# An attention and mixture-of-experts layer on eight cores: x's first half in two sets, small products in the output banks, the first tile's mix ahead, new orders

## Chip, cores and metric

One Trainium2 chip, eight cores, each with its own share of the output; the metric is the device time of the slowest core in microseconds (us), the median of the runs. TensorE is PE, VectorE is DVE, ScalarE is ACT, GpSimd is POOL, SyncE is SP.

## What is computed

x is 2 x 1024 x 128. With mod = silu(c) @ wmod, cut into sa, ca, ga, sb, cb, gb, the layer computes

```python
h = layernorm(x) * (1 + ca) + sa
x = x + ga * attention(h, Wq, Wkv, Wo)      # 16 query heads of 64, one key/value head, rotary, causal
h = layernorm(x) * (1 + cb) + sb
x = x + gb * moe(h)                         # softmax router over 8 experts, top 2, y_e = h @ W_e.T + b_e
```

ga and gb are first held away from zero (size at least 0.25). Everything is float32; where a matmul has to be quick, a value is cut into a high and a low float32r part.

## The kernel before

A core has 32 rows out of each of the 8 blocks of 128 rows of one batch, 256 queries for 16 heads, and all 1024 keys. Its 256 rows make two tiles u of 128. Every engine runs a list of stages written out by hand (`ORDERS`), in that order; `name/i/j@n` on PE also names which of four PSUM buffers X0 to X3 (`BUFFERS`) it fills. X0 and X1 are two banks wide (scores, experts), X2 and X3 one. A buffer is filled again only once its last reader has signalled (`take`, L395; `wait_taken`). Two more banks, O0 and O1, hold the sums of the products with the values, for even and odd j.

The stages, with the lines of the profile:

- Head. `stats` (DVE, L760), `rstd` (POOL, L972), `normed` (ACT, L629), `xT` (PE, L494), `hT` (ACT, L637) norm and turn the rows, in three sets: 0 and 1 are blocks 0 to 3 and 4 to 7 of the keys, 2 is the core's own rows. `q` and `kv` (PE, L517 and L502) project; `qrope`, `qadd`, `krope`, `kadd` rotate; `qT`, `kT` turn (PE, L524 and L510); `qhigh`, `khigh` (ACT), `qlow`, `klow` (DVE, L843 and L822) and `vhigh`, `vlow` cut in two parts. Group 1 of the keys and tile 1 of the queries are rotated by POOL from copies in SBUF (`kvraw`, `qraw`).
- Modulation. `mod/0` (sa, ca) and `mod/1` (L467, the other four) are products of 128 columns of wmod with silu(c), into an X buffer. `gates` (PE L487, ACT L644) spreads ga and gb over the partitions. `picks` (POOL, L988) and `shifts` (PE L479, DVE L794) work out what sb adds to the experts' biases and to the router's logits. `scale/0` and `scale/1` (POOL, L1041) multiply Wo and the experts' weights by the gates; `means` (L799, L700) adds a column to Wo.
- Middle. For each block row j: `scores/j/m` (PE L403, width (j+1) x 128, high and low keys, a mask at the end), `max` (DVE L748), `exp` (ACT L607, with its sum), `recip` (DVE L852), `norm` (POOL L1034: P times 1/sum). Then for each key block kb of j: `turn/j/kb` (PE L532, four transposes), `split` (ACT L677, the high part), `plow` (DVE L858, the low part), `pv/j/kb` (PE L436, two products with the values). A block in `SPLIT_BY_POOL` is copied whole by ACT and split by POOL (`psplit`, L1027); one in `UNSPLIT` is copied whole and multiplied in float32, once. `o/j` (ACT L687, DVE L864) takes the sums out of O. A ring of 4 holds the parts. Scores wider than a bank were cut at 512.
- Tail. `wo/u` (PE L541, DVE L874: centred residual and its statistics), `res/u` (DVE L888: the residual itself), `rstd2` (POOL), `norm2T` (PE L553), `h2T`, `router` (PE L557), `top` (DVE L896, ACT L703), `weights` (DVE L914), `expert/u` (PE L575, 4 x 2 products of 512 columns; ACT L707 takes the last `ACT_EXPERTS[u]` experts), `combT`, `bias/u` (PE L565: biases and ACT's experts), `mix/u` (DVE L922: the other experts, then the sum with bias/u), and the store by SP (L388).

`warm/n/k` (L462) on PE are k products of ones that no one reads. All loads but one are issued by SP in the order of `DMAS`.

## Time and profile before

| | us |
|---|---|
| median of 3 runs | 100.23 (99.83 to 101.82) |
| profiled execution, its own time | 100.09 |
| its span on the slowest core (core 3) | 98.3 |
| spans of the eight cores | 97.1 to 98.3 |

Times in the rows are us from the start of the span. A timeline row gives start, duration, engine, line, operation, written and read tiles and the count of instructions merged. A matmul's duration holds its way through the array, so a stream goes at the distance of the starts, not at the durations. PEld is the load of the stationary operand, which runs beside PE.

### The profile page before, as it was taken

How to read it: one execution, taken by the hardware profiler on the slowest of the kernel's cores; microseconds unless marked ns; L12 is line 12 of the kernel's file. 1: busy time of each engine (PE TensorE's matmuls, PEld its weight loads, DVE VectorE, ACT ScalarE, POOL GpSimd, SP SyncE). 2: the span in 40 equal slices, each digit the busy share in tenths (PEclk: the TensorE clock that was granted, in tenths of full speed). 3: DMA queues.
4: the chain of work that ended last, by engine and by line, in shares of the span. 5: the costliest groups of instructions: out<-in, count | busy, mean ns of one | idle time of the engine just before them, and what ended most of it. 6: DMA issues, size and time to landing. Idle time of an engine off the chain costs nothing.

```text
span 98.3 us, 1733 instructions; the slowest of 8 cores (97.1 to 98.3 us)
## 1 busy us (share of the span) xinstructions
...
## 2 busy tenths in 40 slices
...
DMA packets 2473, 3.49 MB, mean 36 GB/s; under 512 B 408, under 2 KB 1568, under 8 KB 2464
## 3 DMA queue, kind: packets, MB, share of 16 engines
...
q14 instruction: 5, 0.04, 0.1%
q10 hardware_dynamic: 144, 0.00, 0.1%
...
## 4 chain that ended last, share of the span: by engine, by line
PE 63%; DVE 15%; ACT 14%; issue 4%; POOL 1%; DVEq 0%; ACTq 0%; POOLq 0%
PE X L538 13%; PE X L423 12%; PE X L466 9%; PE O L453 8%; PE O L458 8%; ACT P L615 6%; DVE q_parts L849 3%; ACT q_parts L676 2%; PE X L573 2%; PE X L484 2%; PE X L550 2%; PE X L580 2%; ACT P_high L684 2%; DVE q_sin L836 1%; DVE q_rows L842 1%
## 5 line engine op out<-in xcount | busy, mean ns | idle before, releaser
L1039 POOL TENSOR_TENSOR P<-P,recips 128x1024 f32<-128x1024 f32 (+4 forms) x23 | 34.6, 1520 | 1.6 <-DVE recips L857 1.6
L615 ACT ACTIVATE P<-X,max_neg 128x128 f32<-128x128 f32 (+7 forms) x32 | 23.7, 747 | 2.5 <-DVE max_neg L748 2.1
L748 DVE TENSOR_REDUCE max_neg<-X 128x1 f32<-128x640 f32 (+7 forms) x23 | 22.7, 985 | 1.1 <-PE X L428 0.8
L862 DVE TENSOR_TENSOR P_low<-X,P_high 128x512 fp32r<-128x512 f32 x28 | 18.8, 684 | 3.8 <-ACT P_high L684 3.5
L538 PE MATMUL X<-ident_sb,P 128*128 128x128 f32 x144 | 20.4, 274 | 0.1
L684 ACT CAST P_high<-X 128x512 fp32r<-128x512 f32 x28 | 15.9, 589 | 4.9 <-PE X L538 4.2
L538 PEld LDWEIGHTS X<-ident_sb,P 128*128 128x128 f32 x144 | 16.4, 140 | 3.6 <-DVE P_low L862 1.3
L466 PE MATMUL X<-ones_r 128*128 128x512 f32 x37 | 14.0, 507 | 2.7 <-POOL ones_r L1055 1.3
L453 PE MATMUL O<-P_high,values 128*128 128x512 f32 x35 | 15.8, 451 | 0.0
L423 PE MATMUL X<-k_high,q_parts 128*128 128x512 f32 (+3 forms) x48 | 14.9, 370 | 0.2
L458 PE MATMUL O<-P_low,values 128*128 128x512 f32 x35 | 14.0, 401 | 0.0
L423 PE MATMUL X<-k_low,q_parts 128*128 128x512 f32 (+3 forms) x48 | 13.7, 345 | 0.0
L466 PEld LDWEIGHTS X<-ones_r 128*128 128x128 f32 x37 | 8.1, 234 | 5.5 <-issue 2.7
L423 PEld LDWEIGHTS X<-k_high,q_parts 128*128 128x128 f32 x48 | 8.1, 189 | 3.1 <-issue 1.1
L976 POOL TENSOR_TENSOR rstd<-var_eps,minus_half 128x4 f32<-128x4 f32 (+1 forms) x3 | 2.7, 910 | 9.8 <-DVE var_eps L771 9.8
L1033 POOL TENSOR_TENSOR P_low<-P_whole,P_high 128x512 fp32r<-128x512 f32 x7 | 9.0, 1285 | 0.6
L423 PEld LDWEIGHTS X<-k_low,q_parts 128*128 128x128 f32 x48 | 8.4, 189 | 0.9
L872 DVE TENSOR_TENSOR oT<-O,o_low 64x256 f32<-64x256 f32 (+1 forms) x18 | 6.9, 382 | 1.4 <-ACT o_low L693 1.2
L458 PEld LDWEIGHTS O<-P_low,values 128*128 128x128 f32 x35 | 6.7, 191 | 0.7 <-POOL P_low L1033 0.3
L453 PEld LDWEIGHTS O<-P_high,values 128*128 128x128 f32 x35 | 6.6, 189 | 0.5
L615 ACT ACTIVATION_READ_ACCUMULATOR P<-X,max_neg 128x1 f32 x32 | 6.5, 203 | 0.0
L849 DVE TENSOR_TENSOR q_parts<-X,q_parts 64x512 fp32r<-64x512 f32 x8 | 5.5, 689 | 0.5 <-ACT q_parts L676 0.3
...
## 6 DMA issues: line engine op xcount, KB each, us to landing
...
wo_raw<-wo_dram SPq DMA_DIRECT2D x1, 512.0 KB, 8.7
we_raw<-expert_w_dram SPq DMA_DIRECT2D x1, 512.0 KB, 9.5
...
```

What stands on the lines that cost most here:

```text
L423: nc.tensor.matmul(to[:, c0:c1], stationary, moving, start=banks[n] not in banks[:n], stop=(c1 != (j + 1) * T and (j + 1) * T > BANK and b ...
L453: nc.tensor.matmul(o[:], both, P_high[n % RING][:], start=(kb == 0), stop=False)
L458: nc.tensor.matmul(o[:], both, P_low[n % RING][:], start=False, stop=(kb == j)).then_inc(products, 1)
L466: nc.tensor.matmul(to[:, 0:BANK], ones_r[:, 0:T], ones_r[:], start=True, stop=True)
L538: last = nc.tensor.transpose(to[:, quad * T:(quad + 1) * T], P[:, PLACE[j] % WHOLE, quad, kb * T:(kb + 1) * T], ident_sb[:])
L615: last = nc.scalar.activation(P[:, at, quad, 0:width], from_[:, base:base + width], ACT.Exp, bias=max_neg[:, at, quad:quad + 1], accum_out ...
L684: nc.scalar.copy(P_high[n % RING][:], from_[:, 0:COLS]).then_inc(probs_high, 1)
L748: nc.vector.tensor_reduce(to, chunks, AX.X, ALU.max, negate=True).then_inc(max_ready, 1)
L849: last = nc.vector.tensor_tensor(head_columns(u, h, e)[others], turned_heads(from_, rows), head_columns(u, h, e)[rows], ALU.subtract)
L862: nc.vector.tensor_tensor(P_low[n % RING][:], X[AT[turned][0]][:, 0:COLS], P_high[n % RING][:], ALU.subtract)\
L1033: nc.gpsimd.tensor_tensor(P_low[n % RING][:], P_whole[n % RING][:], P_high[n % RING][:], ALU.subtract).then_inc(pool_low, 1)
L1039: nc.gpsimd.tensor_tensor(P[:, at, q0:q1, 0:width], P[:, at, q0:q1, 0:width], recips[:, at, q0:q1].unsqueeze(2).to_broadcast([T, q1 - q0, ...
```

## The change

- x's first half comes in two DMAs and is normed in two sets: `SETS` are blocks 0-1, 2-3, 4-7 and the own rows, all in one tensor. `xT`, `hT`, `stats`, `rstd`, `normed` run per set; `kv` waits for each set where it needs it.
- `mod/1` goes into O0 and the shift products into O1; the first product with the values in each bank waits for their readers. `picks` is one copy on ACT onto the diagonal of a tensor that POOL has zeroed.
- Scores of width 640 are cut in two of 320, each in its bank; maximum and exponential read both banks with one pattern.
- `UNSPLIT` and `SPLIT_BY_POOL` are new: POOL splits 4 blocks and not 7, two are multiplied whole and not one, DVE makes 30 low parts and not 28.
- ACT takes two experts of each tile and not 4 and 3; DVE takes six of each.
- The choice of the two experts is one comparison and a sum in place of three small instructions.
- The last sum of `mix` is a stage of its own, `fin`. On DVE `mix/0` stands ahead of `wo/1` (the second residual), `fin/0` behind `h2T/1`, `res/1` behind the weights. On PE `expert/0` stands ahead of `wo/1`, `norm2T/0` and `router/0` inside block row 7, `bias/0` ahead of `router/1`.
- New orders on all engines: mod/1 and the shift products ahead of kT/0, kv/1 behind scores/0/1, gates behind scores/7/2 and not in the head, scores further ahead of the products with the values; `scale/0` on POOL behind norm/6/0 and not before norm/2/0.

The core of the diff (of the orders, the parts that the text speaks of):

```diff
-UNSPLIT = {(2, 0)}
-SPLIT_BY_POOL = {(2, 1), (3, 3), (4, 3), (6, 1), (6, 6), (7, 2), (7, 4)}
+UNSPLIT = {(1, 0), (1, 1)}
+SPLIT_BY_POOL = {(2, 0), (3, 0), (3, 3), (4, 4)}
...
-OWN_ROWS = 2
-
-ACT_EXPERTS = {0: 4, 1: 3}
+SETS = [(0, 2), (2, 4), (4, 8), (8, 10)]
+OWN_ROWS = len(SETS) - 1
+ROWS = BLOCKS + TILES
+
+ACT_EXPERTS = {0: 2, 1: 2}
 
...
-        warm/0/10@3 mod/0@0 warm/1/5@3 xT/2@0 warm/2/4@3 q/0/0@1 q/1/0@3 warm/3/1@2 q/0/1@2 warm/4/1@0 xT/0@0
-        qT/0/0@1 q/1/1@3 kv/0@0 warm/5/8@3 xT/1@2 kT/0@3 warm/6/1@1 qT/0/1@1 kv/1@2 scores/0/0@0 mod/1@3
-        scores/0/1@1 qT/1/0@2 scores/1/0@0 gates@3 scores/2/0@1 shifts@3 scores/2/1@0 kT/1@2 scores/3/0@1 turn/0/0@3
...
-        pv/6/5 turn/7/2@3 pv/6/6 turn/7/3@2 turn/7/4@0 pv/7/0 turn/7/5@1 turn/7/6@3 pv/7/1 pv/7/2 norm2T/0@2 pv/7/3
-        turn/7/7@0 pv/7/4 pv/7/5 pv/7/6 pv/7/7 router/0@0 warm/7/3@3 wo/1@1 expert/0@0 norm2T/1@2 combT/0@3
-        warm/8/1@1 router/1@2 expert/1@1 bias/0@3 combT/1@2 warm/9/3@2 bias/1@2""",
+        warm/0/10@3 mod/0@0 warm/1/5@3 xT/3@2 warm/2/4@3 q/0/0@0 q/1/0@3 q/0/1@2 xT/0@1 xT/1@3 q/1/1@0 qT/0/0@1
+        kv/0@3 mod/1 qT/0/1@2 shifts kT/0@0 warm/3/2@1 xT/2@1 qT/1/0@2 scores/0/0@0 scores/0/1@1 kv/1@3 scores/1/0@0
+        qT/1/1@3 scores/2/0@1 warm/4/5@2 kT/1@2 warm/5/1@3 scores/2/1@0 turn/0/0@3 scores/3/0@1 warm/6/1@3
+        turn/1/0@3 scores/3/1@0 pv/0/0 turn/1/1@3 scores/4/0@1 pv/1/0 turn/2/0@2 scores/4/1@0 scores/4/2@1 pv/1/1
...
+        scores/7/1@0 pv/4/0 pv/4/1 scores/7/2@1 gates@2 turn/5/0@3 scores/7/3@0 pv/4/2 turn/5/1@2 turn/5/2@1
+        turn/5/3@3 pv/4/3 pv/4/4 pv/5/0 pv/5/1 wo/0@2 turn/5/4@0 pv/5/2 turn/5/5@3 pv/5/3 turn/6/0@2 turn/6/1@1
+        pv/5/4 turn/6/2@3 pv/5/5 pv/6/0 turn/6/3@0 turn/6/4@2 turn/6/5@1 pv/6/1 pv/6/2 turn/6/6@0 pv/6/3 pv/6/4
...
+        turn/7/0@1 turn/7/1@2 pv/6/5 turn/7/2@0 pv/6/6 turn/7/3@3 norm2T/0@2 pv/7/0 turn/7/4@0 pv/7/1 router/0@2
+        pv/7/2 turn/7/5@3 turn/7/6@1 turn/7/7@2 pv/7/3 pv/7/4 pv/7/5 pv/7/6 pv/7/7 expert/0@0 wo/1@2 combT/0@3
+        warm/7/2@1 norm2T/1@1 bias/0@3 router/1@1 expert/1@0 combT/1@1 warm/8/4@3 bias/1@1""",
...
-        silu normed/2 hT/2 normed/0 mask qraw/1/0 hT/0 qhigh/0/0 qraw/1/1 normed/1 vhigh/0 hT/1 khigh/0 qhigh/0/1
-        kvraw/1 exp/0/0 exp/0/1 qhigh/1/0 gates exp/1/0 exp/2/0 khigh/1 exp/2/1 split/0/0 split/1/0 exp/3/0
+        silu normed/3 hT/3 normed/0 normed/1 qraw/1/0 hT/0 hT/1 mask qhigh/0/0 qraw/1/1 picks qhigh/0/1 normed/2
+        khigh/0 vhigh/0 hT/2 qhigh/1/0 exp/0/0 exp/0/1 kvraw/1 vhigh/1 qhigh/1/1 exp/1/0 exp/2/0 khigh/1 split/0/0
+        exp/2/1 split/1/0 exp/3/0 o/0 exp/3/1 exp/4/0 split/1/1 split/2/0 exp/4/1 exp/4/2 split/2/1 o/1 exp/4/3
...
+        exp/6/1 split/4/1 exp/6/2 split/4/2 exp/6/3 o/3 split/4/3 exp/7/0 split/4/4 exp/7/1 gates split/5/0 exp/7/2
+        split/5/1 exp/7/3 means split/5/2 o/4 split/5/3 split/5/4 split/5/5 split/6/0 split/6/1 split/6/2 o/5
...
-        stats/2 silu mod/0 ident stats/0 qrope/0/0 qadd/0/0 stats/1 qrope/0/1 krope/0 qadd/0/1 kadd/0 qlow/0/0
-        vlow/0 klow/0 qlow/0/1 max/0/0 recip/0/0 max/0/1 mod/1 recip/0/1 max/1/0 max/2/0 qlow/1/0 shifts recip/1/0
...
-        plow/7/3 o/6 plow/7/5 plow/7/6 plow/7/7 o/7/0 o/7/1 top/0 weights/0 wo/1 res/1 h2T/1 top/1 weights/1 mix/0
-        mix/1""",
+        ident stats/3 silu stats/0 mod/0 stats/1 qrope/0/0 qadd/0/0 qrope/0/1 stats/2 qadd/0/1 krope/0 kadd/0
+        qlow/0/0 qlow/0/1 klow/0 shifts vlow/0 max/0/0 max/0/1 qlow/1/0 recip/0/0 recip/0/1 max/1/0 qlow/1/1 max/2/0
+        mod/1 recip/1/0 recip/2/0 max/2/1 plow/0/0 max/3/0 klow/1 recip/2/1 max/3/1 recip/3/0 max/4/0 o/0 recip/3/1
...
+        plow/7/2 o/6 plow/7/3 plow/7/4 top/0 plow/7/5 plow/7/6 plow/7/7 weights/0 o/7/0 o/7/1 mix/0 wo/1 h2T/1 fin/0
+        top/1 weights/1 res/1 mix/1 fin/1""",
...
-        consts rstd/2 rstd/0 rstd/1 qrope/1/0 qrope/1/1 norm/0/0 picks krope/1 norm/0/1 centre norm/1/0 scale/0
-        norm/2/0 norm/2/1 norm/3/0 norm/3/1 psplit/2/1 norm/4/0 norm/4/1 norm/4/2 norm/4/3 psplit/3/3 norm/5/0
-        norm/5/1 norm/5/2 norm/5/3 vlow/1 psplit/4/3 norm/6/0 norm/6/1 norm/6/2 norm/6/3 norm/7/0 norm/7/1 norm/7/2
-        psplit/6/1 norm/7/3 rstd2/0 psplit/6/6 psplit/7/2 psplit/7/4 scale/1 rstd2/1""",
+        consts rstd/3 centre rstd/0 rstd/1 qrope/1/0 rstd/2 qrope/1/1 krope/1 vlow/1 norm/0/0 norm/0/1 norm/1/0
+        norm/2/0 norm/2/1 norm/3/0 norm/3/1 psplit/2/0 norm/4/0 norm/4/1 psplit/3/0 norm/4/2 norm/4/3 norm/5/0
+        norm/5/1 psplit/3/3 norm/5/2 norm/5/3 norm/6/0 psplit/4/4 scale/0 norm/6/1 norm/6/2 norm/6/3 norm/7/0
+        norm/7/1 norm/7/2 norm/7/3 rstd2/0 scale/1 rstd2/1""",
...
+def cuts(j):
+
+    width = (j + 1) * T
+    cut = width if width <= BANK else width // 2 if width == BANK + T else BANK
+    return [(0, cut), (cut, width)][:1 + (width > BANK)]
+
+
+def in_banks(scores, j):
+
+    cut, width = cuts(j)[0][1], (j + 1) * T
+    if cut == BANK:
+        return scores[:, 0:width].unsqueeze(1)
+    return scores.rearrange("p (b c) -> p b c", b=2)[:, :, 0:cut]
+
...
+                elif kb == 0:
+                    pe.wait_ge([gate_cols_ready, shifts_taken][PLACE[j]], 1)
...
+                        to, filled = O[0], mod_full
...
+                    pe.wait_ge(loaded["small"], 16)
...
+                        nc.tensor.matmul(O[1][0:EXPERTS, 0:DIM], shift_picks[:, e, :], we_raw[:, e, :], start=(e == 0), stop=(e == EXPERTS - 1))
+                    nc.tensor.matmul(O[1][:, DIM:DIM + EXPERTS], shift_picks[:, 0, 0:1].to_broadcast([DIM, T]), gate_sb, start=True, stop=True)\
+                        .then_inc(shifts_full, 1)
...
+                        for s, (first, _) in enumerate(SETS):
+                            if first == g * SLOTS + i:
+                                wait_taken(pe, ("xT", s))
...
+                elif name == "picks":
+                    act.wait_ge(consts_ready, 1)
+                    act.wait_ge(mod_full, 1)
+                    diagonals = shift_picks[:].rearrange("p e m -> p (e m)")[:, 0:EXPERTS * EXPERTS:EXPERTS + 1]
+                    nc.scalar.copy(diagonals, O[0][:, SB:SB + 1].to_broadcast([DIM, EXPERTS])).then_inc(shifts_ready, 1)
...
+                    nc.vector.tensor_tensor(chosen[:], expert_iota[:].unsqueeze(1).to_broadcast([T, TOPK, EXPERTS]),
+                                            top_idx[:, 0:TOPK].unsqueeze(2).to_broadcast([T, TOPK, EXPERTS]), ALU.is_equal).then_inc(chosen_ready, 1)
...
+                    nc.vector.reciprocal(e_rec[:], e_sum[:])
+                    dve.wait_ge(chosen_ready, u + 1)
+                    link(nc.vector.tensor_tensor(both[:], chosen[:, 0], chosen[:, 1], ALU.add))
...
+                elif name == "fin":
+
+                    u = stage[1]
+                    here = EXPERTS - ACT_EXPERTS[u]
+                    if here:
+                        dve.wait_ge(even_done[u], (here + 1) // 2 + (here >= 2))
```

## Rows read from the trace of the kernel before

**Rows 1.** The page, its first line.
```profile
span 98.3 us, 1733 instructions; the slowest of 8 cores (97.1 to 98.3 us)
```

**Rows 2.** Middle: stretch, length, busy us of PE, PEld, DVE, ACT, POOL; PEclk, DMA.
```profile
20.20:43.60 23.40, 23.00 (x154) 18.80 (x154) 20.97 (x43) 20.84 (x58) 21.91 (x21) 1.00 0.01 2
43.60:60.00 16.40, 16.32 (x102) 13.88 (x100) 15.09 (x31) 14.76 (x30) 15.52 (x14) 1.00 0.00 1
60.00:84.00 24.00, 24.00 (x154) 20.06 (x152) 18.67 (x36) 17.28 (x33) 21.97 (x18) 1.00 0.00 1
```

**Rows 3.** Timeline of the head: start, duration, engine, line, operation, tiles, count.
```profile
17.80 0.60 PE L515 MATMUL X<-ident_sb,k_rows 128*128 128x128 f32 x4
...
19.29 0.69 DVE L826 TENSOR_TENSOR k_low<-X,k_high 128x512 fp32r<-128x512 f32 x1 [0.26 <-ACT k_high L664]
...
20.28 0.31 PE L423 MATMUL X<-k_high,q_parts 128*128 128x128 f32 x1
...
20.28 1.39 DVE L849 TENSOR_TENSOR q_parts<-X,q_parts 64x512 fp32r<-64x512 f32 x2 [0.30 <-ACT q_parts L676]
...
20.81 0.98 PEld L476 LDWEIGHTS X<-silu,wmod_sb 128*128 128x128 f32 x8
...
25.95 0.47 ACT L615 ACTIVATE P<-X,max_neg 128x256 f32<-128x256 f32 x1
...
26.08 1.91 PE L484 MATMUL X<-we_raw,shift_picks 128*8 128x128 f32 x16 [0.16 <-ACT gates L646]
```

**Rows 4.** SP's issue of we, and its time from issue to landing.
```profile
6.83 0.58 SPq L381 DMA_DIRECT2D we_raw<-expert_w_dram  x1
...
we_raw<-expert_w_dram SPq DMA_DIRECT2D x1, 512.0 KB, 9.5
```

**Rows 5.** Timeline of PE and DVE in the middle.
```profile
38.74 1.02 PE L447 MATMUL O<-P_whole,values 128*128 128x512 f32 x2
...
42.07 0.51 PE L423 MATMUL X<-k_low,q_parts 128*128 128x512 f32 x2
...
42.41 0.27 PE L428 MATMUL X<-mask_rows,mask_pick 128*128 128x128 f32 x1
...
61.72 1.27 DVE L862 TENSOR_TENSOR P_low<-X,P_high 128x512 fp32r<-128x512 f32 x2
```

**Rows 6.** Timeline of POOL.
```profile
28.88 1.89 POOL L1039 TENSOR_TENSOR P<-P,recips 128x1024 f32<-128x1024 f32 x1 [0.36 <-DVE recips L857]
...
30.73 2.39 POOL L1045 TENSOR_TENSOR wo_g<-wo_raw,gates 128x1024 f32<-128x1024 f32 x1
...
42.11 3.67 POOL L1039 TENSOR_TENSOR P<-P,recips 128x640 f32<-128x640 f32 x3
...
72.08 1.89 POOL L1039 TENSOR_TENSOR P<-P,recips 128x1024 f32<-128x1024 f32 x1
```

**Rows 7.** Timeline of PE, the turn of the last block row.
```profile
75.25 1.04 PE L538 MATMUL X<-ident_sb,P 128*128 128x128 f32 x8
```

**Rows 8.** Timeline from the last product with the values to the end.
```profile
83.61 0.39 PE L458 MATMUL O<-P_low,values 128*128 128x512 f32 x1
...
86.97 1.88 PE L580 MATMUL X<-we_g,h2T 128*128 128x512 f32 x4
...
87.80 0.35 DVE L882 SCALAR_TENSOR_TENSOR x_centred<-X,x_centred 128x128 f32<-128x128 f32 x1
...
89.89 0.23 DVE L902 SCALAR_TENSOR_TENSOR logits<-X,rstd,logit_shift 128x8 f32<-128x8 f32 x1 [0.54 <-PE X L560]
...
91.88 0.23 DVE L921 TENSOR_SCALAR comb_rstd<-comb,rstd 128x8 f32<-128x8 f32 x1
...
92.02 0.34 DVE L936 SCALAR_TENSOR_TENSOR out_sb<-X,comb_rstd,x_own 128x128 f32<-128x128 f32 x1
...
93.77 0.34 DVE L936 SCALAR_TENSOR_TENSOR out_sb<-X,comb_rstd,x_own 128x128 f32<-128x128 f32 x1
...
96.03 0.29 DVE L952 TENSOR_TENSOR out_sb<-out_sb,X 128x128 f32<-128x128 f32 x1 [0.56 <-PE X L573]
```

More of the change, by code:

```diff
@@ L94 @@
-    ("sp", "we"), ("sp", "eb")]
+    ("act", "c"), ("sp", "xo"), ("sp", "wm0"), ("sp", "x0"), ("sp", "x1"), ("sp", "wq0"), ("sp", "rope_q"), ("sp",
+    "wkv"), ("sp", "rope_k0"), ("sp", "wq1"), ("sp", "small"), ("sp", "x2"), ("sp", "rope_k1"), ("sp", "mod1"),
+    ("sp", "wo"), ("sp", "we"), ("sp", "eb")]
 BUFFERS = 4
@@ L283, in build @@
         y_odd = sb("y_odd", [T, DIM])
-        y_act = sb("y_act", [T, TILES, max(1, *ACT_EXPERTS.values()), DIM])
+        y_act = [sb(f"y_act{u}", [T, max(1, ACT_EXPERTS[u]), DIM]) for u in range(TILES)]
         X = [ctx.enter_context(nc.psum_tensor(f"X{i}", [T, 2 * BANK if i < 2 else BANK], f32)) for i in range(BUFFERS)]
@@ L380, in start_dma @@
+                "small": lambda: (small_sb[:], dram["small"]),
+                "mod1": lambda: (wmod_sb[:], dram["mod1"]),
+                "wo": lambda: (wo_raw[:], dram["wo"].rearrange("p (h d) -> p h d", d=DIM)),
+                "we": lambda: (we_raw[:], dram["we"].rearrange("p (e d) -> p e d", d=DIM)),
+                "eb": lambda: (eb_sb[:], dram["eb"]),
             }[name]()
@@ L498, in stage_ @@
                     to, filled = take(stage)
-                    for i in range(TILES if s == OWN_ROWS else SLOTS):
-                        last = nc.tensor.transpose(to[:, i * T:(i + 1) * T], normed[:, s, i, :], ident_sb[:])
+                    for i, b in enumerate(range(*SETS[s])):
+                        last = nc.tensor.transpose(to[:, i * T:(i + 1) * T], normed[:, b, :], ident_sb[:])
                     last.then_inc(filled, 1)
@@ L631, in stage_ @@
                     act.wait_ge(shift_ready[s], 1)
-                    for i in range(TILES if s == OWN_ROWS else SLOTS):
-                        from_ = x_own[:, i, :] if s == OWN_ROWS else x_sb[:, s * SLOTS + i, :]
-                        last = nc.scalar.activation(normed[:, s, i, :], from_, ACT.Identity,
-                                                    bias=shift[:, s, i:i + 1], scale=rstd[:, s, i:i + 1])
+                    for b in range(*SETS[s]):
+                        last = nc.scalar.activation(normed[:, b, :], x_sb[:, b, :], ACT.Identity, bias=shift[:, b:b + 1], scale=rstd[:, b:b + 1])
                     last.then_inc(normed_ready[s], 1)
```

240 lines of the change are left out of this document (98 added, 142 removed).

## The prediction

> **What bounds the kernel now.** First the page: the span is 98.3 us [rows 1]. Its profiled execution took 100.09, so 1.79 us lie around the span; the median of the runs shown is 100.23, 0.14 above it. Second, the busy time by stretch [rows 2]: the middle, from the first scores to the last product with the values, has PE busy all the time (23.00 of 23.40, 16.32 of 16.40, 24.00 of 24.00 us), but DVE with 20.97 of 23.40 and 15.09 of 16.40, ACT, and POOL with 21.97 of 24.00 are close behind. The granted clock is 1.00 throughout, so it enters no term. Third, the timeline gives three stages. Head: the first scores start at 20.28 [rows 3]. Middle: 20.28 to 83.84 (the last pass starts at 83.61 and takes 0.23, as far as such passes lie apart) [rows 8]. Tail: 83.84 to the last sum at 96.03 + 0.29 = 96.32, then about 2.0 us for the store [rows 8]. In the tail DVE is the thread: x_centred of the second tile starts at 87.80, its logits at 89.89, its weights at 91.88, and only then the mix of the first tile at 92.02 and of the second at 93.77 [rows 8]. I call the end of the middle T: 83.84 before.
>
> **Head: the first scores, +0.4 us, hidden again.** x's first half in two DMAs adds one issue on SP's queue, about half a us for all behind it: wq, ropes, x's second half, mod1, wo, we, eb. Those are mostly limited by the transfers themselves, so we land as before near 6.83 + 9.5 = 16.3 [rows 4], or up to 0.5 later. DVE gets four more small instructions (stats in two sets) and ACT one more hT, in time they spend waiting for transfers and PE. PE now does mod/1 (0.98) and the shift products (1.9, with the two for the logits 2.1) [rows 3] ahead of kT/0, where eight fillers ran. The added wait: shifts stands on PE until we has landed and ACT has copied the picks; behind it stand kT/0, xT/2, qT/1/0 and the scores. 16.4 + 2.1 = 18.5, so kT/0 comes at about 18.6 against 17.80 [rows 3]. What hides it is DVE: after kadd it now does both halves of qlow (1.39 each [rows 3], from about 17.2) before klow, so klow runs from 19.95 against 19.29, and the scores start at 20.7 against 20.28: +0.4. If we is half a us later, about 0.4 more shows. The earlier gain is mostly not seen either: ACT now has kvraw/1, vhigh/1 and qhigh/1/1 ahead of exp/1/0, so by my walk exp/1/0 starts where it did (25.95) [rows 3]. ACT's picks (one copy of 8 columns) takes 0.2, and POOL loses its two, 0.7.
>
> **Middle, by PE's own work.** Removed after the first scores: mod/1 0.98 and the shift products 2.1 [rows 3]. The 640-wide rows in cuts of 320: now a 512 and a 128 lie 0.34 apart (42.07 to 42.41) [rows 5], and two of 320 cost, by columns from the 0.23 of 512, 0.29; 8 pairs save 0.4. Bounds: 0 (a 320 costs as much as half of a pair) and 0.8 (if the 0.11 of the short one fell away). The Trainium skill's "TensorE: Matmul & The Clock Gate", section "Back-to-back issue gap", gives about 81 ns for 128 columns and 131 ns for 512 in a stream; by it both cuts would cost about 0.21 and the edit would bring nothing, a total 0.4 us higher. The rows here show 0.34 for the pair, so this trace does not agree with the page, and I keep the row. Added: kv/1 now behind scores/0/1, eight products like mod/1's, 0.9; the router's product 0.2; one more unsplit product, which takes 1.02 [rows 5] where a split pair takes 0.47: +0.55. Sum -0.98 - 2.1 - 0.4 + 0.9 + 0.2 + 0.55 = -1.8. The seven fillers of the new order in this stretch (7 x 0.23 = 1.6) stand where PE waits anyway; without that cover they cost 1.6. T by PE = 83.84 + 0.4 - 1.8 = 82.4.
>
> **Middle, by POOL.** POOL now splits 4 instead of 7 blocks, but in the part that decides, from norm/4/0 to norm/7/3, it has three as before. There it loses vlow/1 (0.7) and gains scale/0 (2.34, from 30.73 to 33.07) [rows 6]: 42.11 to 72.08 + 1.89 is 31.9, so 33.5. Ahead of it, from norm/1/0 (28.88) to norm/4/0 (42.11) it took 13.2, now 13.2 - 2.34 = 10.9, and norm/1/0 starts as before, since kvraw/1, krope/1 and vlow/1 come first (picks, centre and krope/1 stood ahead of it before). That makes 28.9 + 10.9 + 33.5 = 73.3, plus about 1.0, as psplit/3/0 must wait for exp/5/0 on ACT: 74.3. From turn/7/0 to the end PE took 83.84 - 75.25 = 8.6 [rows 7, 8], now 8.8: T by POOL = 83.1. There is one wait more: scale/0 needs gates, which PE now makes only after scores/7/2 and ACT evicts behind exp/7/1, and norm/6/1 to norm/7/3 are queued behind it on POOL. By my walk that costs 0 to 0.8: T up to 83.9. PE's count and POOL's lie 1.5 us apart and both must be met; some of POOL's waits will be shorter than my walk has them, so I take a little under POOL's low end: **T = 83.05, -0.8**. DVE is the third: it takes over splits at 0.61 to 0.68 each (two in 1.27) [rows 5]: 30 instead of 28, +1.3, four of them after 65 us, where it has 5 us idle in 24 [rows 2]; mod/1 and means only move. Between the scores of j=5 and the last max it has some 17 us of work beside PE's 16.2, so it can cost up to 1, and nothing is gained from it. shifts on DVE (0.4) stands before max/0/0, while that waits for the scores. The waits of pv/0/0 and pv/1/0 for the O banks end near 29 us, four us ahead.
>
> **Tail, 12.48 us from T before (96.32 - 83.84).** Taken off DVE's chain: the first tile's mix and last sum, 93.77 - 92.02 = 1.75 [rows 8]; it now runs in the time in which PE does expert/0 (1.88) [rows 8] and then wo/1. expert/0 ahead of wo/1 makes wo/1 end at T + 3.6, not T + 3.0; DVE's mix/0 (six experts, about 2.0) ends at T + 3.8, so x_centred starts there, against 87.80 - 83.84 = 3.96: -0.1. Without this cover the mix would cost its 2.0 again. The wait of the last sum for the biased product (about 0.56 before 96.03) goes, as ACT mixes two and not three experts of tile 1: -0.5; the sixth expert on DVE costs +0.27. In the router chain, logits to weights, 91.88 - 89.89 = 1.99, three small instructions become one and a sum of eight: -0.4 (bounds 0 and -0.5). res/1 moves from before h2T/1 to before mix/1: 0. bias/0 (0.95) and fin/0 (0.3) now stand before router/1 on PE and logits on DVE: PE ends norm2T/1 at T + 4.75, bias/0 at 5.7, router/1 at 5.95: +0.45. Sum -0.1 - 1.75 - 0.5 + 0.27 - 0.4 + 0.45 = **-2.0**, bounds -2.6 and -1.3. What is late next is DVE alone: mix/1 with its last sum, no PE wait.
>
> **Total.** 100.09 - 0.8 - 2.0 = 97.3 us; against the median, 2.9% less.
>
> **The rivals.**
> B, the middle is free: the POOL and DVE waits do not bind, idle time in the first 20 us of the middle shrinks by 0.5 below PE's count, T = 81.9; 100.09 - 1.95 - 2.0 = 96.1. For it: scores of j=4 come earlier on ACT, since qhigh/1/1 and one o are out of their way. Against it: [rows 2], three engines within 10% of full.
> C, DVE and the gates take the place of PE: DVE's 17 us for 16.2 plus the 0.8 of the gates, T = 84.1 to 84.8; with a tail of -1.6 the total is 98.8 to 99.4, say 98.9. For it: the same rows. Against: DVE's load after 60 us (18.67 of 24.00) is slack that can be drawn on.
> D, the other side: POOL stands at scale/0 until the gates come. Each us beyond POOL's own slack goes one to one into turn/7/0. It decides from 2.8 us of waiting, as then the gains are used up; with 3.5 us the total is 97.3 + 3.5 = 100.8. For it: POOL has 2.03 us free in 24 [rows 2], and the gates hang on scores/7/2. Against: by PE's order the gates come 1 us or less after POOL is there.
>
> **How the numbers follow.** Forecast 0.57 (96.6 to 98.1), B 0.21, C 0.18, D 0.04. The range is 95.3 to 99.0: B with the larger tail gain below, C above; about 0.1 lies outside at either end. A measurement of this kernel tells about 2% from no change, that is 98.2 and 102.2. Faster by over 2%: forecast and B, 0.78. Within 2%: C and half of D, 0.20. Slower: 0.02.
>
> **What would show it.** Right: first scores near 20.7, kT/0 behind the shift products at 18.6; last norm of j=7 ending at 74 to 75; T at 82.4 to 83.9; two cuts of 320 at about 0.29; x_centred at T + 3.85, the last sum ending at T + 10.5. Wrong: POOL idle over 1.5 us before wo_g; PE waiting for we past 17; DVE without a gap from 44 to 62 while PE waits; the mix of tile 0 ending after wo/1 by more than 0.5.

## The result and the profile after

The changed kernel takes 99.63 us (median of 12 runs, from 99.38) beside 100.28 for the kernel before on the same chip: ratio 0.9957, 95% interval 0.9937 to 0.9978. That is 0.4% faster, clear of no change by the interval but well within 2% of it, not the 2.9% of the forecast, and 99.63 lies above the range (95.3 to 99.0). A later repetition (e16) gave 0.9966 (0.9924 to 1.0009).

In the profiled execution of the changed kernel x arrived about 2 us late in core 3, the slowest, so that its span says nothing about the change:

```profile
span 99.4 us, 1717 instructions; the slowest of 8 cores (96.9 to 99.4 us)
```

I therefore read core 4 of both kernels. Three lengths are compared throughout: the start of the first scores, the **stretch** from there to T, and the **tail** from T to the end of the last sum. With any of these kernels a whole die is granted a lower clock in some executions, or one core starts late; such runs are left out of the ratios, and the cores of such a die out of the lengths. Stretch and tail agree between the eight cores within 0.06 us before and after, and within 0.12 us in the experiments (e4, e5 and one core of e12 apart, where the clock fell), which makes them far sharper than the times; in core 4 of the kernel before the three lengths are 19.55, 63.53 and 12.47.

Timeline of the head after, core 4 (start, duration, engine, line, operation, count):

```profile
16.01 1.91 PE L505 MATMUL O<-we_raw,shift_picks 128*8 128x128 f32 x16 [0.38 <-issue]
...
18.09 0.63 PE L538 MATMUL X<-ident_sb,k_rows 128*128 128x128 f32 x4
...
19.38 0.69 DVE L851 TENSOR_TENSOR k_low<-X,k_high 128x512 fp32r<-128x512 f32 x1 [0.16 <-ACT k_high L688]
...
20.21 0.30 PE L437 MATMUL X<-k_high,q_parts 128*128 128x128 f32 x1 [0.16 <-DVE k_low L851]
```

They answer [rows 3]: kT/0 stands behind the shift products, the first scores behind k_low. 20.21 against 19.55 is +0.7. How early x lands differs from core to core; the start of the keys' projection (kv/0) follows it. Counted from there, the first scores start 7.23 later in this core, 6.34 before: +0.9. In five of the eight cores it is 7.10 to 7.11, so +0.8. The keys' projection itself starts no earlier for x's first half in two sets (median of the cores 13.34, before 13.20).

Busy time of the same stretches after, core 4 (columns as in [rows 2]):

```profile
20.20:43.60 23.40, 22.55 (x137) 18.69 (x138) 19.40 (x40) 21.51 (x59) 17.79 (x16) 1.00 0.01 2
43.60:60.00 16.40, 16.07 (x95) 13.19 (x94) 15.40 (x29) 14.86 (x28) 14.56 (x13) 1.00 0.00 0
60.00:84.00 24.00, 23.95 (x158) 20.17 (x156) 21.73 (x49) 17.23 (x35) 18.87 (x12) 1.00 0.01 2
```

POOL lost 8 us of work against [rows 2], and PE is still nearly full. DVE has taken over 3 us of work after 60 us. The middle's end on POOL and PE, then the tail:

```profile
58.91 0.61 POOL L1046 CAST P_high<-P_whole 128x512 fp32r<-128x512 f32 x1 [0.94 <-ACT P_whole L710]
59.60 1.27 POOL L1048 TENSOR_TENSOR P_low<-P_whole,P_high 128x512 fp32r<-128x512 f32 x1
60.83 2.39 POOL L1060 TENSOR_TENSOR wo_g<-wo_raw,gates 128x1024 f32<-128x1024 f32 x1
63.19 12.36 POOL L1054 TENSOR_TENSOR P<-P,recips 128x896 f32<-128x896 f32 x7
75.51 0.56 POOL L1018 TENSOR_TENSOR rstd<-var_eps,minus_half 128x1 f32<-128x1 f32 x1
```

```profile
75.60 1.09 PE L561 MATMUL X<-ident_sb,P 128*128 128x128 f32 x8
...
84.08 0.49 PE L475 MATMUL O<-P_low,values 128*128 128x512 f32 x1
84.41 1.88 PE L603 MATMUL X<-we_g,h2T 128*128 128x512 f32 x4
86.13 1.95 PE L573 MATMUL X<-wo_g,oT 128*128 128x129 f32 x16
```

```profile
86.23 0.35 DVE L961 SCALAR_TENSOR_TENSOR out_sb<-X,comb_rstd,x_sb 128x128 f32<-128x128 f32 x1
...
88.19 0.35 DVE L907 SCALAR_TENSOR_TENSOR x_centred<-X,x_centred 128x128 f32<-128x128 f32 x1
...
90.08 0.29 DVE L981 TENSOR_TENSOR out_sb<-out_sb,X 128x128 f32<-128x128 f32 x1 [0.55 <-PE X L596]
90.29 0.22 DVE L927 SCALAR_TENSOR_TENSOR logits<-X,rstd,logit_shift 128x8 f32<-128x8 f32 x1
...
91.76 0.23 DVE L946 TENSOR_SCALAR comb_rstd<-comb,rstd 128x8 f32<-128x8 f32 x1
...
92.28 0.35 DVE L961 SCALAR_TENSOR_TENSOR out_sb<-X,comb_rstd,x_sb 128x128 f32<-128x128 f32 x1
...
94.67 0.29 DVE L981 TENSOR_TENSOR out_sb<-out_sb,X 128x128 f32<-128x128 f32 x1 [0.36 <-PE X L596]
```

turn/7/0 on PE (75.60) follows right behind POOL's last norm (over at 75.5), with wo_g ahead of seven norms in one row. T is 84.08 + 0.25 = 84.33. In the kernel before, the last norm was over 53.7 behind the first scores and T came 9.9 after that [rows 3, 6, 8]; here it is 55.3 and 8.8. So POOL's end came 1.6 us later, and PE, which had been 1.3 us behind POOL at turn/7/0 [rows 6, 7], gave back 1.1 of it: the stretch grew by 0.6. In the tail the first tile's mix (86.23) fits between T and x_centred (88.19, T + 3.86), bias and last sum of tile 0 stand ahead of the logits, and the end is at 94.96. So core 4 has 20.21, 64.12 and 10.63: first scores +0.66, stretch +0.59, tail -1.84, in all -0.6. The tail did what was forecast. The question is why the stretch grew where 1.2 less was forecast.

### The profile page after: what moved, and what is told of

Read it like the earlier page. It is cut to its first block, busy times and chain, and to the rows that moved or that the text cites. A ratio compares the mean times of both kernels' runs of the same rounds, so it can differ in the third digit from the quotient of the medians.

```text
span 99.4 us, 1717 instructions; the slowest of 8 cores (96.9 to 99.4 us)
## 1 busy us (share of the span) xinstructions
PE 93.5 (94%) x526; PEld 73.5 (74%) x526; DVE 79.7 (80%) x202; ACT 69.0 (69%) x157; POOL 64.5 (65%) x64
## 4 chain that ended last, share of the span: by engine, by line
PE 73%; DVE 11%; ACT 8%; issue 4%; POOL 1%; DVEq 0%; ACTq 0%; POOLq 0%
PE X L561 15%; PE X L437 15%; PE X L483 10%; PE O L470 8%; PE O L475 8%; PE X L603 4%; PE X L573 4%; DVE max_neg L778 3%; PE O L464 2%; ACT P L641 2%; ACT normed L659 1%; DVE X L862 1%; DVE q_sin L861 1%; DVE P_low L887 1%; PE X L596 1%
## 5 line engine op out<-in xcount | busy, mean ns | idle before, releaser
L887 DVE TENSOR_TENSOR P_low<-X,P_high 128x512 fp32r<-128x512 f32 x30 | 20.1, 687 | 2.2 <-ACT P_high L708 1.8
L708 ACT CAST P_high<-X 128x512 fp32r<-128x512 f32 x30 | 17.2, 586 | 6.2 <-PE X L561 5.4
L771 DVE TENSOR_REDUCE max_neg<-X 128x1 f32<-128x640 f32 (+3 forms) x16 | 16.4, 1022 | 2.2 <-PE X L443 2.0
L437 PE MATMUL X<-k_high,q_parts 128*128 128x512 f32 (+4 forms) x48 | 15.0, 372 | 0.8 <-ACT P L641 0.3
L470 PE MATMUL O<-P_high,values 128*128 128x512 f32 x34 | 15.1, 443 | 0.0
L437 PE MATMUL X<-k_low,q_parts 128*128 128x512 f32 (+4 forms) x48 | 13.6, 342 | 0.0
L1018 POOL TENSOR_TENSOR rstd<-var_eps,minus_half 128x1 f32<-128x1 f32 x2 | 1.1, 558 | 10.4 <-DVE var_eps L912 10.4
L778 DVE TENSOR_REDUCE max_neg<-X 128x2 f32<-128x256 f32 (+3 forms) x7 | 6.4, 916 | 1.2 <-PE X L448 1.1
L1039 POOL TENSOR_TENSOR q_cos<-q_raw,rope_q 128x512 f32<-128x512 f32 x2 | 2.5, 1270 | 5.1 <-DVE q_rows L867 5.1
```

Source lines behind the costliest of these rows:

```text
L437: nc.tensor.matmul(to[:, column:column + width], stationary, moving, start=banks[n] not in banks[:n], stop=(banks[n] == 0 and (j + 1) * T ...
L470: nc.tensor.matmul(o[:], both, P_high[n % RING][:], start=(kb == 0), stop=False)
L708: nc.scalar.copy(P_high[n % RING][:], from_[:, 0:COLS]).then_inc(probs_high, 1)
L771: nc.vector.tensor_reduce(to, in_banks(from_[:], j).unsqueeze(1), AX.XY, ALU.max, negate=True).then_inc(max_ready, 1)
L778: nc.vector.tensor_reduce(to, chunks, AX.X, ALU.max, negate=True).then_inc(max_ready, 1)
L887: nc.vector.tensor_tensor(P_low[n % RING][:], X[AT[turned][0]][:, 0:COLS], P_high[n % RING][:], ALU.subtract)\
```

## The experiments

First all of them in one table: the lengths (medians of the cores, good to 0.02), and the ratio to the kernel before with its 95% interval, or the fastest runs of the two on the same chip where no interval could be had. Kernels called half or light, and the one with three shift products, leave a part of the computation out, as their expectations say; only their lengths matter.

| kernel | stretch | tail | time |
|---|---|---|---|
| before | 63.55 | 12.47 | |
| before, new tail (e2; e15) | 63.95 | 10.82 | 0.996 (0.986 to 1.006); 0.985 (0.979 to 0.991) |
| the same, j = 4 in cuts of 320 (e8) | 63.96 | 10.82 | 0.992 (0.974 to 1.010) |
| the tail alone, two splits kept on POOL, new choice (e17) | 63.69 | 11.45 | 99.39 beside 99.92 |
| before, three shift products (e9) | 63.45 | 12.47 | 1.000 (0.996 to 1.004) |
| changed (e16) | 64.11 | 10.64 | 0.996 (0.994 to 0.998); 0.997 (0.992 to 1.001) |
| changed, old tail (e1) | 64.11 | 12.55 | none to compare |
| changed, half low parts on DVE (e3) | 63.84 | 10.64 | 99.69 beside 99.84 |
| changed, half splits on DVE and ACT (e7) | 63.43 | 10.64 | 0.982 (0.971 to 0.993) |
| changed, half norms on POOL (e6) | 63.83 | 10.63 | 1.000 (0.988 to 1.013) |
| changed, gates and scale/0 as early as before, behind a stall (e4) | 68.97 | 10.63 | 104.61 beside 99.84 |
| changed, shift products late (e5) | 64.63 to 66.83 | 10.64 | 101.93 beside 100.18 |
| changed, gates early (e10) | 64.01 | 10.64 | 0.991 (0.987 to 0.995) |
| changed, gates and recip early (e13) | 63.99 | 10.64 | 1.001 (0.995 to 1.006) |
| changed, light products on PE (e11) | 63.74 | 10.64 | 0.992 (0.990 to 0.994) |
| light products, gates, recip (e14) | 63.06 | 10.64 | 0.989 (0.982 to 0.996) |
| changed, no fillers (e12) | 63.91 | 10.64 | 99.81 beside 99.98 |

**The tail by itself: e1 and e2.** e1 is the changed kernel with the old order behind pv/7/7; e2 is the kernel before with the new order from turn/7/0 on.

```
e1, pe:    expert/0@0 wo/1@2 combT/0@3 ...   ->  warm/7/3@3 wo/1@1 expert/0@0 ...
e1:        ACT_EXPERTS = {0: 2, 1: 2}        ->  {0: 4, 1: 3}
e2 (the other way): new tail orders, ACT_EXPERTS = {0: 2, 1: 2},
           SPLIT_BY_POOL without (7, 2) and (7, 4), fin apart from mix
```

> The changed kernel with the second half of its tail put back: expert/0 behind wo/1, the first tile's mix and last sum behind the second tile's weights, bias/0 behind expert/1, four and three experts on ACT. Everything up to the last product with the values stays. If the tail is worth what the prediction gave it (2.0, of which the router's shorter chain and its earlier place stay here), this is 1.6 to 2.1 us slower than the changed kernel, about 101.4, so slower than the kernel before by 1.1 to 1.3. If the tail's gain was mostly not there, within 0.5 of the changed kernel.

> The kernel before, with its own head and middle, and only the new tail: mix/0 ahead of the second residual, its last sum apart, two experts of each tile on ACT, norm2T/0 and router/0 inside block row 7, and POOL rid of the two splits of block row 7 that would hold the experts' weights. The old choice of the experts (three small instructions) stays. Theory 1 and 2 (the middle of the changed kernel lost what its tail gained): 1.5 to 2.0 us faster than before, about 98.4, and 1 us or more faster than the changed kernel. Rival (head and middle of the change are neutral and the tail is worth 0.4 only): equal to the changed kernel, 99.6.

The tail grew to 12.55 in e1 with the stretch unchanged: 1.9, as expected. In e2 the tail is 10.82, 1.65 shorter, but the stretch is 0.4 longer. Alone the new tail brings about 1.2, more than the whole change. e15 repeats e2 beside the changed kernel (e16) to make sure of that.

> The kernel before with the new tail alone, once more beside the changed kernel on the same chip. From the stages of the undisturbed cores: stretch 63.94 and tail 10.82, against 64.10 and 10.63 of the changed kernel, and first scores 0.4 to 0.7 us earlier. So 0.4 to 0.9 us less than the changed kernel, 1.0 to 1.4 less than before. If the earlier first scores are an accident of the load times and not of the orders, the two are within 0.2.

> The changed kernel itself beside the others, 0.4 to 0.6 us below the kernel before, as first measured.

The intervals of e15 (0.979 to 0.991, from only two runs, 98.63 and 99.24) and of e16 (0.992 to 1.001, from nine, the fastest 99.66) just fail to overlap; e2 had 98.93 and 98.99. The lengths say where the difference lies. Stretch and tail together are 74.77 in e2 and 74.75 in the changed kernel: the same. What is left is the head: from the start of the keys' projection to the first scores it is 6.33 in e2 and 6.34 in e15, and 7.11 in the changed kernel (7.17 in e16). From the start of the keys' projection to the last sum the medians are 82.4 before, 81.1 with the new tail alone, 81.9 changed. So the tail alone beats both kernels, and the new head costs 0.8 of the 1.3 that the tail brings; what the new middle loses against the old one is as much as the new choice of experts gains (0.2).

**Whether DVE or POOL holds the middle: e3, e7, e6.**

```
e3:  wide = COLS // 2 if (3, 1) <= (j, kb) <= (5, 0) else COLS   # plow
     P_low[..][:, 0:wide] = X[..][:, 0:wide] - P_high[..][:, 0:wide]
e7:  the same, and ACT's casts of these blocks over wide columns
e6:  norm of j >= 5 on POOL: width //= 2  # half of the probabilities stay as they are
```

> The changed kernel, in which DVE works out only half of the columns of the low parts of the seven blocks that it splits between the scores of block row 5 and the last of block row 7 (the other half of each product with the values then adds a stale low part: left out of the computation). PE, ACT and POOL do the same work. DVE is relieved of 7 x 0.27 = 1.9 us. Theory 1 (DVE holds the middle: it is full from 44 to 63 us, and PE waits for scores' buffers): PE waits less for them, the total falls by 1.0 to 1.9. Theory 2 (POOL holds it, through the gates and wo_g): nothing, under 0.3.

> The changed kernel with the casts on ACT and the low parts on DVE of the eight blocks from (3,1) to (5,0), besides the one before them, over half the columns (the other half of those blocks keeps an older block's values). With the low parts alone halved, T fell only by about 0.3 although DVE lost 2.4 us. Theory T1a (ACT stands right behind DVE in the loop of max, exp and scores): with ACT's 2.5 us gone as well T falls by 0.8 to 1.5 in all. Theory T1b (PE's own work from 60 us on, behind the gates and turn/5/0, is what is left): T stays within 0.2 of the half-low run, and the gain shows as idle time on all three.

> The changed kernel with POOL's norms of j = 5 to 7 over half the columns only (half of the probabilities stay unnormalised). POOL loses about 10 us of work. Theory T2 (POOL sets T through norm/7/3, which ended at 75.5 with turn/7/0 right behind it): T falls by 1 us or more, until DVE and PE bind. Theory T1 (DVE up to 62 us, PE after it): POOL's end moves by several us but T by 0.5 at most, the sum of the two PE gaps around turn/7/0 (0.2 and 0.3).

DVE with 1.9 us less work (seven low parts from 0.69 to 0.42; the 2.4 in the expectation of e7 is too high) gives 0.27 of stretch, far less than the 1.0 to 1.9 of a DVE bound. With ACT's casts halved too it is 0.68, between the two ranges that I had given (up to 0.5, and 0.8 to 1.5), so ACT stands close behind DVE. In both, POOL's last norm is still over 8.8 ahead of T as in the changed kernel; it came 0.3 and 0.7 earlier, with no POOL work taken away.

e6 is not the test of POOL that it was meant to be. POOL lost 9 us and the stretch 0.28, but POOL then waited for DVE's last reciprocal (core 4):

```profile
73.50 1.04 POOL L1056 TENSOR_TENSOR P<-P,recips 128x512 f32<-128x512 f32 x1 [2.86 <-DVE recips L882]
```

Its last norm was over 54.2 behind the first scores, only 1.1 earlier than in the changed kernel, not several us. e13 below takes that wait away.

**What the removed products were worth: e9, e12, e8.** In the trace before, core 4, the shift products stand between two score jobs:

```profile
24.85 0.33 PE L433 MATMUL X<-mask_rows,mask_pick 128*128 128x128 f32 x2
25.34 1.91 PE L484 MATMUL X<-we_raw,shift_picks 128*8 128x128 f32 x16 [0.15 <-ACT gates L646]
27.18 0.39 PE L485 MATMUL X<-small_sb,mod_cols 128*128 128x8 f32 x2
27.42 0.42 PE L423 MATMUL X<-k_high,q_parts 128*128 128x384 f32 x1
```

and after, with the products gone from there, the same score job (scores/2/1) comes 7.51 behind the first scores where it came 7.87, 0.36 earlier, although 3.1 us of products had left the time between the two:

```profile
24.93 0.34 PE L448 MATMUL X<-mask_rows,mask_pick 128*128 128x128 f32 x2
25.10 1.37 PE L483 MATMUL X<-ones_r 128*128 128x512 f32 x5
26.50 0.66 PE L538 MATMUL X<-ident_sb,k_rows 128*128 128x128 f32 x4
26.91 0.47 PE L483 MATMUL X<-ones_r 128*128 128x512 f32 x1
27.72 0.41 PE L437 MATMUL X<-k_high,q_parts 128*128 128x384 f32 x1 [0.34 <-ACT P L641]
```

kv/1, kT/1 and six fillers have moved in ahead of it, and it still waits 0.34 for ACT's exponentials of its buffer. To test that, e9 takes five of the eight shift products out of the kernel before, e12 the seven fillers out of the changed one, and e8 adds the new cuts of j = 4 to e2.

```
e9:   for e in range(EXPERTS)                  ->  for e in range(3)
e12:  scores/2/0@1 warm/4/5@2 kT/1@2 warm/5/1@3 scores/2/1@0 -> scores/2/0@1 kT/1@2 scores/2/1@0
      scores/3/0@1 warm/6/1@3 turn/1/0@3       ->  scores/3/0@1 turn/1/0@3
e8:   e2 with cuts(j), in_banks() and the views that use them
```

> The kernel before with three of the eight shift products on PE (the shift of the other experts is left out): PE loses 1.2 us between scores/2/0 and scores/2/1. Theory F (these products stood in time in which PE waits anyway, so taking them out of the middle gave nothing): scores/2/1 starts where it did (27.4 us on a core whose first scores start at 19.55) and the stretch from the first scores to T stays within 0.2 of 63.55. Theory P (PE's own work is what the middle is made of, as the forecast counted it): the stretch shrinks by 1.0 to 1.2.

> The changed kernel without the seven fillers of the middle (five and one ahead of scores/2/1, one ahead of turn/1/0). If they stand only where PE waits, the stretch stays within 0.1 of 64.1 and scores/2/1 starts at the same time. If the clock needs them, the granted clock falls below 1.00 somewhere between 26 and 36 us and the time is over 101. If they do cost, the stretch falls by up to 1.6.

> The kernel before with the new tail (as in the run of the tail alone) and with the 640-wide rows of j = 4 in cuts of 320. PE saves 0.4 us. If PE's work binds in the old middle, T falls by 0.4 and the time by 0.4 against the tail alone (98.9 to 98.5); if DVE and ACT bind, T stays within 0.1 and the time is 98.8 to 99.0. Against the kernel before in either case 1.0 to 1.6 less.

e9, core 4 (its first scores start at 20.32, 0.77 later than in core 4 of the kernel before):

```profile
26.12 0.82 PE L484 MATMUL X<-we_raw,shift_picks 128*8 128x128 f32 x6 [0.16 <-ACT gates L646]
26.86 0.39 PE L485 MATMUL X<-small_sb,mod_cols 128*128 128x8 f32 x2
28.08 0.41 PE L423 MATMUL X<-k_high,q_parts 128*128 128x384 f32 x1 [0.83 <-ACT P L615]
```

The freed time turns into a wait of 0.83 for ACT, the score job starts 7.76 behind the first scores (7.87 before), and of 1.2 us removed 0.1 arrives at T. The fillers were nearly free too: 1.6 us out, 0.20 gained. And the 0.4 of the cuts, which PE does save, brings nothing in the order before. Theory F holds.

**What the moved gates cost: e4, e10, e13.** e4 puts gates back ahead of turn/1/0 and scale/0 behind norm/1/0.

```
e4,  pe:   scores/3/0@1 warm/6/1@3 turn/1/0@3  ->  scores/3/0@1 gates@2 turn/1/0@3
     pool: norm/1/0 norm/2/0  ->  norm/1/0 scale/0 norm/2/0;  act: gates behind split/0/0
e10, pe:   scores/2/0@1 warm/4/4@2 gates@2 scores/2/1@0 kT/1@2 turn/0/0@3
     act:  exp/1/0 gates exp/2/0;  dve: mod/1 ahead of max/1/0;  pool as e4
e13:       e10 with recip/7/3 on DVE ahead of plow/5/5, not behind o/5
```

> The changed kernel with the gates' product on PE behind scores/3/0, the gates on ACT behind split/0/0 and wo_g on POOL behind norm/1/0, that is about where they were before, and not behind scores/7/2 and norm/6/0. One filler product goes. Theory 2 (POOL holds the middle): the last norm ends 1.5 to 2.3 us earlier, the total falls by 0.8 or more. Theory 1: POOL's earlier end is not used, as PE waits for POOL only 0.3 us ahead of turn/7/0: within 0.4 of the changed kernel; a loss of up to 0.5 if early norms come late.

> The changed kernel with gates back among the fillers ahead of scores/2/1 (buffer 2 straight after four fillers), its copy on ACT behind exp/1/0, mod/1 on DVE ahead of max/1/0 and scale/0 on POOL behind norm/1/0. In the earlier attempt the gates waited 2.1 us on PE for klow/1 to free their buffer, and that stall is taken out here. If the gates' 0.65 us on PE and scale/0's 2.4 us on POOL cost time where they now stand (behind scores/7/2, in the full stretch), T falls by 0.5 to 1.0 and the stretch from the first scores to T is 63.1 to 63.6 in place of 64.1. If the stretch is set elsewhere, it stays within 0.2 of 64.1. If PE has another gap of about 2 us near 31 us, the granted clock falls again and the time is above 101.

> The changed kernel with the gates early (as in the run before) and on DVE recip/7/3 ahead of plow/5/5 in place of behind o/5. With the gates early POOL stood 1.7 us ahead of norm/7/3, waiting for that reciprocal, which DVE makes only at 73.4 although exp/7/3 is over at 65. Theory Q (the last norm of POOL sets turn/7/0 and with it the end): norm/7/3 ends near 73.8, and the stretch shrinks to 63.4 to 63.8 (PE's own gaps ahead of turn/7/0 were 0.2 and 0.5). Theory PE (PE's work alone sets the end there): 63.9 to 64.0 as with the gates early alone. The time against the changed kernel: 0.3 to 0.6 less by the first, 0.1 less by the second.

e4 took at least 104.61 us by an oversight of mine: buffer 2 was still kT/1's, so PE stood until klow/1 on DVE, and ACT and POOL behind it. Core 0, the wait and the busy time around it:

```profile
32.56 0.91 PE L510 MATMUL X<-ident_sb,gate_cols 128*128 128x128 f32 x4 [2.08 <-DVE k_low L849]
```

```profile
28.00:32.00 4.00, 2.48 (x16) 2.15 (x15) 3.35 (x7) 1.97 (x6) 2.20 (x2) 1.00 0.00 0
32.00:36.00 4.00, 2.60 (x10) 2.17 (x11) 0.58 (x2) 2.49 (x8) 2.03 (x1) 0.61 0.00 0
36.00:40.00 4.00, 4.00 (x16) 3.41 (x16) 1.30 (x2) 2.29 (x8) 4.00 (x4) 0.54 0.00 0
```

T lies near 89.2 in place of 84.4: a 2.1 us stall cost about 5, as the granted clock went down to 0.54. e10 takes the stall away. Its stretch is 0.10 shorter, not 0.5, though POOL is now early. What kept POOL's end in place in e10 (core 4) is seen first, the same reciprocal as in e6, and that it did not matter is seen in e13 (core 3), both on POOL:

```profile
73.70 1.89 POOL L1053 TENSOR_TENSOR P<-P,recips 128x1024 f32<-128x1024 f32 x1 [1.72 <-DVE recips L881]
```

```profile
61.63 12.37 POOL L1053 TENSOR_TENSOR P<-P,recips 128x896 f32<-128x896 f32 x7
73.96 0.56 POOL L1017 TENSOR_TENSOR rstd<-var_eps,minus_half 128x1 f32<-128x1 f32 x1
```

In e13 POOL's last norm is over 53.4 behind the first scores, in the changed kernel 55.3, and the stretch is the same as in e10. Theory Q falls: POOL alone does not set the end. PE, with whatever else it waits for, ends only 0.12 earlier once POOL is out of its way.

**PE and POOL together: e11 and e14.** e11 lets PE do the products of the low parts of j = 5 to 7 over half the columns; e14 does that in e13.

```
wide = COLS // 2 if j >= 5 and kb < j else COLS
matmul(o[:, 0:wide], both, P_low[n % RING][:, 0:wide], ...)
```

> The changed kernel with the products of the low parts of j = 5 to 7 over half the columns (18 products; the low parts of the other half are left out): PE loses 18 x 0.12 = 2.1 us, most of it after 60 us. Theory T1b (from scores/7/3 on PE's own work sets T): the stretch falls by 1.2 to 2.1. Theory T2 (POOL through norm/7/3): by 0.4 at most, since turn/7/0 starts right behind POOL's last norm; then PE's gaps before turn/7/0 grow to over 1.5 us.

> The same kernel as the one with recip/7/3 early, and the products of the low parts of j = 5 to 7 over half the columns besides (2.1 us less on PE; those low parts are left out). Light products alone took 0.35 us off the stretch and POOL's end in the way alone; early gates alone 0.13. If PE and POOL hold the last 20 us jointly, both together give 1.2 to 2.0 us (stretch 62.1 to 62.9). If a third engine (DVE with its splits of j = 7) is right behind them, the two together give no more than 0.7.

e11: 0.37 of 2.1 us, and PE now waits for POOL's last norm:

```profile
75.59 1.09 PE L562 MATMUL X<-ident_sb,P 128*128 128x128 f32 x8 [0.59 <-POOL P L1055]
```

e14: 1.05, where the sum of the single edits is 0.12 + 0.37 = 0.49. So PE and POOL hold the end jointly. 1.05 is less than the 1.2 that I had put as the low end and more than the 0.7 of a third engine right behind, so a third may follow closely. After 60 us the waits that PE's weight loads have in e14 (core 3) are mostly for DVE's low parts (0.6 and 0.5 us in all); whether DVE is the third was not tried.

**What the new tail takes from the stretch: e17.** e2 with the splits of (7,2) and (7,4) left on POOL, as before, and with the new choice of experts.

> The kernel before with the new tail, the new choice of experts (one comparison and a sum), and the splits of (7,2) and (7,4) kept on POOL. The stretch of the tail alone was 63.95 against 63.55 before, with norm2T/0 and router/0 moved within it on PE and these two splits moved to DVE. If the DVE splits cost the 0.4, the stretch is back at 63.6 to 63.7; if it is PE's router/0 and waits for norm2T/0 (its eviction on ACT), it stays at 63.9 or grows. The tail should be 10.63 to 10.65, as in the changed kernel (10.82 without the new choice). Time 1.3 to 1.8 less than before by the first, 1.2 to 1.4 by the second; in both cases below the changed kernel.

The stretch falls from 63.95 to 63.69, so DVE's two splits cost 0.26 of the 0.4; the rest is left for the router's early steps with what they wait for, by subtraction. But the tail grows to 11.45, because expert/0 now waits for its weights, which POOL scales behind the splits (core 3):

```profile
82.96 0.50 PE L459 MATMUL O<-P_low,values 128*128 128x512 f32 x1
84.00 0.70 PE L581 MATMUL X<-we_g,h2T 128*128 128x512 f32 x1 [0.54 <-POOL we_g L1055]
```

With expert/0 right behind T, a POOL free of late splits is part of the tail's gain: 0.8 us, for 0.26 paid.

**An earlier head: e5.** The changed kernel with the shift products back behind scores/2/0 in place of five fillers, and khigh/0 and klow/0 pulled forward.

```
pe:   kv/0@3 mod/1 qT/0/1@2 kT/0@0 ...   scores/2/0@1 shifts kT/1@2
act:  qhigh/0/1 khigh/0 normed/2;  dve: qlow/0/0 klow/0 qlow/0/1
```

> The changed kernel with the shift products (2.1 us of PE) put back behind scores/2/0, in the place of five fillers, khigh/0 ahead of normed/2 on ACT and klow/0 ahead of qlow/0/1 on DVE. Theory H (the late first scores are carried through the middle one to one): the first scores start 1.0 to 1.6 us earlier than with the changed kernel's order (20.2 where x lands at the usual time), the stretch from there to T stays between 64.1 and 64.9 because the later blocks still hang on x's second half, and T falls by 0.3 to 1.0. Theory S (the middle hangs on DVE and POOL from 25 us on, not on when it begins): T within 0.2 of the changed kernel's and the earlier scores are lost before exp/1/0.

Miss for both theories. kT/0 started 1.7 us earlier (16.39), but the first scores at 20.88, later than in the changed kernel (20.21), with the keys' projection at the same time. No core kept its full clock: their means are 0.950 to 0.983, the stretches 64.63 to 66.83. Busy time and granted clock of core 4:

```profile
14.00:17.00 3.00, 2.03 (x17) 1.54 (x15) 2.90 (x7) 2.19 (x5) 2.84 (x5) 1.00 0.16 61
17.00:18.00 1.00, 0.14 (x2) 0.13 (x1) 0.95 (x3) 0.92 (x3) 1.00 (x2) 0.95 0.00 0
18.00:19.00 1.00, 1.00 (x2) 0.37 (x2) 0.97 (x2) 1.00 (x4) 1.00 (x1) 0.50 0.00 0
...
20.00:21.00 1.00, 1.00 (x7) 0.98 (x5) 0.35 (x1) 0.59 (x1) 0.51 (x1) 0.50 0.00 0
```

PE stood 0.80 ahead of kT/0 and 0.86 behind it, and was granted half of its clock from 18 to 21. Taking the products out of that place without fillers cost more than they did. Whether the same order with fillers gains was not tried.

Theory H, that late first scores are carried through the middle one to one, can be read elsewhere. In five executions of the new head one core had its first scores about 1.1 us later than the others, counted from the keys' projection (8.2 to 8.3 for 7.1), and its stretch was that of the others: 64.13 for 64.12 (e16, core 1), 63.81 for 63.83 (e3, core 3), 63.42 for 63.43 (e7, core 6), 63.73 for 63.74 (e11, core 7), 64.00 for 63.99 (e13, core 4). Nothing of the delay was hidden.

## Why the prediction was wrong, by its own steps

**Head: mis-sized by a half, and not hidden.** Forecast: first scores +0.4, and hidden again. Counted from the keys' projection, kT/0 came +0.8 as forecast (+1.2 in core 4, where the shift products stood another 0.38), but the first scores +0.8 (+0.9 in core 4). The term is DVE's row of both halves of qlow and then klow: klow starts 6.3 behind the keys' projection (core 7), forecast 6.0, before 5.3. "Hidden again" fails too. POOL's norm/1/0, forecast to start as before, starts 8.25 behind the first scores where it was 8.60, so half of the 0.8 is absorbed by then, and the stretch is longer in the end, not shorter. A core with late first scores ends as much later.

**Middle, by PE's own work: the step that failed.** The sum of -1.8 was counted as if each us of PE were on the path, and put the end of the stretch by PE at 61.7 behind the first scores (82.4 - 20.7); with POOL out of the way (e13) PE takes 64.0. PE's busy share of 23.00 in 23.40 us [rows 2] misled me. A product that fills a wait counts as busy, as a filler does. I wrote that the seven fillers "stand where PE waits anyway", and did not ask what had stood there before: the very 3.1 us that I booked as a gain. e9 prices them: 1.2 us out, 0.1 gained (mod/1's 0.98 was not taken out by itself). The cuts of 320 have the forecast length: in the changed kernel 36.27 to 36.56, 0.29, for 0.34 before [rows 5]. In e8 they gained nothing. The Trainium skill ("TensorE: Matmul & The Clock Gate", section "Back-to-back issue gap"), by whose figures I estimate 0.21 for both cuts, is not borne out by that 0.29; the outcome of that estimate, no gain, came for another reason. And one term was missing: the gates' products moved with scale/0 from 24 us to 59.57, where PE has no wait; e10 prices the two moves together at 0.10.

**Middle, by POOL: the same fault, 0.9 to 1.7 us.** From the last norm to T I had 8.8, and it is 8.8. But the last norm was forecast at 74.3 to 75.1 with first scores at 20.7, that is 53.6 to 54.4 behind them; it was over 55.3 behind them. Most of it arises before norm/4/0: from norm/1/0 to there POOL took 13.2 us, I took off all of scale/0's 2.34 and had 10.9, and it takes 12.0 (28.46 to 40.43, core 4). Half of the freed time became waits for DVE's reciprocals there, 0.74, 0.23 and 0.54, where there were two of 0.16 and 0.17. The rest is psplit/4/4's wait of 0.94 for ACT's copy, where I had none; psplit/3/0's is 1.04, for 1.0. "Some of POOL's waits will be shorter than my walk has them" was a hope, and took the forecast under POOL's own low end. The gates did not make POOL wait (wo_g starts at 60.83 with no idle time), so rival D's mechanism is absent. But moving POOL's end forward by 1.9 (e13) gives only 0.12, unless PE is relieved at the same time (e14).

**Middle, by DVE.** "It can cost up to 1, and nothing is gained": between max/5/2 (44.31) and the end of max/7/3 (63.14) are 18.8 us for the 17 counted. Rival C named this, and its time of 98.9 is the nearest of the four, but its mechanism is only a part: a DVE relieved by 1.9 us gives 0.27, DVE and ACT together 0.68. The DVE splits of j = 7 that I took as free ("5 us idle in 24") cost 0.26 in e17.

**Tail: right, with two terms off.** -1.84 for -2.0, x_centred at T + 3.86 for 3.85, the last sum ending at T + 10.63 for 10.5. The two terms: logits to weights fell from 1.99 to 1.47 (0.5 for 0.4), and the last sum still waits 0.36 for the biased product, which I had as gone. What I left out is that its orders reach into the stretch: 0.4 (e2).

Together: forecast +0.4 - 1.2 - 2.0 = -2.8; measured in core 4 +0.66 + 0.59 - 1.84 = -0.6. The score jobs, DVE's maxima and reciprocals, ACT's exponentials and POOL's norms release one another, and where these rows look, work taken off one of them came back as waits for the next. Open is what binds between 28 and 60 us in the strict sense. No relief of one engine gave more than 0.37 us, and that of two engines gave more than the sum of their parts where both were measured apart (e14).
